# Octonion gate and up projections: three products per pair of components instead of four

## The diff under test

Components are paired (four pairs on each side). For a pair of outputs and a pair of inputs the four signed products become three: one product with the sum of the two inputs, which both outputs share, and one correction for each output. This is done for 8 of the 11 chunks; 3 chunks (`RC`) stay as they were. The shared product of two chunks is made in one bank (4 matmuls), copied by ScalarE to a second bank, and 4 corrections are added in each bank: two chunks of one matrix take 12 matmuls where they took 16. For each half, the 8 chunks of gate and up together take 96 matmuls where they took 128.

The sums of pairs are made by GpSimd and go through 64 small fp32 matmuls (`conv_sums`). The corrections need the components in another layout on the partitions: both halves' high and low parts are stored to a DRAM table and loaded back as pair tiles, by 8 stores and 32 loads for each half, issued by the SP queue. The tables get new forms, the down table's main part is made on GpSimd, and the second half's convolution moves into the first half's down products.

```diff
+            def by_pairs(half):
+                for part, made in enumerate((y0hi_done, y0lo_done)):
+                    sp.wait_ge(made, TPH * (half + 1))
+                    for r in range(R):
+                        sp.dma_start(y0_tab[half][:, r, :, part], plain[half][:, r, part].bitcast(F32)).then_inc(y0_out, 16)
+                sp.wait_ge(y0_out, 2 * R * 16 * (half + 1))
...
+                for apart in (1, 0):
+                    for bp in range(2):
+                        for e0 in range(2):
+                            e1 = e0 ^ apart
+                            first, last = NPAIR * bp + e0, NPAIR * bp + 2 + e1
+                            for r in range(R):
+                                sp.dma_start(by_pair[2 * OB * r:2 * OB * (r + 1), bp, e0, e1].bitcast(F32).rearrange("p w t -> p (w t)"),
+                                             y0_tab[half][first:last + 1:last - first, r].rearrange("k q w t -> k q (w t)")).then_inc(yt_in[apart], 16)
...
+            by_pairs(0)
...
             for j in range(NT):
+                if j == 2:
+                    by_pairs(1)
...
+            def conv_sums(pair):
...
+                for t in range(2):
+                    for n in range(NPT):
+                        for h in range(2):
+                            at = 2 * P * t + 2 * CH * n
+                            v = mm(SUM[pair][64 * h:64 * h + 64, at:at + 2 * CH].rearrange("p (g o) -> p g o", g=4), csum[:, (2 * pair + t) % TPH, n],
+                                   ident.rearrange("p (g r) -> p g r", g=4)[:, :, 2 * CH // 4 * h:2 * CH // 4 * (h + 1)], start=True, stop=True)
...
+            def shared(half, u):
...
+                for t in range(2):
+                    for part in range(2):
+                        v = mm(to[0][:], tk[:, u // 2, t, u % 2], sums[:, t, part], start=(t == 0 and part == 0), stop=(t == 1 and part == 1))
+                v.then_inc(k_mm, 1)
+            def corrections(half, u):
+                a, m = divmod(u, 2)
+                pe.wait_ge(k_done, TRIOS * half + u + 1)
+                for y_ in range(2):
...
+                    for bp in range(2):
+                        e = tile_of(a, y_, bp)
+                        pe.wait_ge(yt_in[e[0] ^ e[1]], 4 * R * 16 * (half + 1))
+                        for part in range(2):
+                            v = mm(RING[u % 3][y_][:], ty[:, a, y_, bp, m], by_pair[:, bp, e[0], e[1], part], start=False, stop=(bp == 1 and part == 1), skip_group_check=True)
+                    v.then_inc((g_mm, u_mm)[m], 1)
+            def by_trios(half, amid, after):
+                shared(half, 0)
+                for u in range(TRIOS):
+                    if u < TRIOS - 1:
+                        shared(half, u + 1)
...
+                    corrections(half, u)
...
+            def shared(half, u):
+                act.wait_ge(k_mm, TRIOS * half + u + 1)
+                nc.scalar.activation(RING[u % 3][1][:], RING[u % 3][0][:], ACT.Copy).then_inc(k_done, 1)
...
+            rest_hidden(2, 0, (2, 3))
+            by_trios(0, {u: ((table, 6 + 2 * u),) for u in range(5)}, {u: ((table, 7 + 2 * u),) for u in range(5)})
...
+            LATE = {0: ((7, late_conv, 0),), 1: ((0, across_conv, 4), (2, across_conv, 5), (3, across_conv, 6), (5, across_conv, 7)),
+                    2: ((0, conv_sums, 2), (3, conv_sums, 3))}
```

More of the change, by code:

```diff
@@ L81, with octonion_signs, pair_terms, tile_of @@
 WHOLE, THREE, TWO, ONE = 9, 14, 21, 32
+def octonion_signs():
+    sign = {(0, 0): (0, 1)}
+    for n in range(1, OCT):
+        sign[0, n] = sign[n, 0] = (n, 1)
+        sign[n, n] = (0, -1)
+    for t in ((1, 2, 3), (1, 4, 5), (1, 7, 6), (2, 4, 6), (2, 5, 7), (3, 4, 7), (3, 6, 5)):
+        for v in range(3):
+            p_, q_, r_ = t[v], t[(v + 1) % 3], t[(v + 2) % 3]
+            sign[p_, q_], sign[q_, p_] = (r_, 1), (r_, -1)
+    by_output = {}
+    for (j, n), (k, v) in sign.items():
+        assert k == j ^ n
+        by_output[k, n] = v
+    return by_output
+SIGN = octonion_signs()
+def pair_terms(a, b):
+    p_, q_ = 2 * (a ^ b), 2 * (a ^ b) + 1
+    s00, s01, s10, s11 = (SIGN[2 * a + i, 2 * b + j] for i in range(2) for j in range(2))
+    assert s00 * s01 * s10 * s11 == -1
+    if s00 == s11:
+        return {p_: s00}, (1, {q_: s01, p_: -s00}), (0, {q_: s10, p_: -s00})
+    return {q_: s01}, (0, {p_: s00, q_: -s01}), (1, {p_: s11, q_: -s01})
+def tile_of(a, y, bp):
+    return tuple(pair_terms(a, 2 * bp + s)[1 + y][0] for s in range(2))
 def pairs(rank, pos, n):
@@ L256, in put @@
                 return t
-        MB = R * HC * P * 4
-        YB = R * TOK * 4
-        r_w = region(EARLY * DC * D * 4)
[L261 to L266, removed]
+        RB = R * RC * P * 4
+        KB = NPAIR * 2 * 2 * MAIN * 4
+        YB = 8 * 2 * HALF * 4
+        SB = 2 * 2 * HALF * 4
+        TABLES = 2 * RB + 3 * KB + YB + SB
+        r_w = region(EARLY * DC * D * 4)
+        tables = Cursor(region(TABLES), TABLES)
+        rest_tab = [tables.put(f"rest{m}", [P, R, RC, P], F32R) for m in range(2)]
+        tk = tables.put("tk", [P, NPAIR, 2, 2, MAIN], F32R)
+        ty = tables.put("ty", [P, NPAIR, 2, 2, 2, MAIN], F32R)
+        by_pair = tables.put("by_pair", [P, 2, 2, 2, 2, HALF], F32R)
+        sums = tables.put("sums", [P, 2, 2, HALF], F32R)
         r_h = region(2 * HC * HALF * 4)
         hid = put("hid", [P, TPH, 2, HC, P], F32R, r_h)
-        md = own("md", [P, HC, D], F32R)
-        acc = own("acc", [P, NT, D], F32)
+        r_md = region(HC * D * 4)
+        md = put("md", [P, HC, D], F32R, r_md)
+        r_acc = region(NT * D * 4)
+        acc = put("acc", [P, NT, D], F32, r_acc)
+        plain = (put("plain0", [P, R, 2, HALF], F32R, r_acc), put("plain1", [P, R, 2, HALF], F32R, r_w))
         r_t = region(4 * D * 4)
@@ L299, in build_adaln_ffn @@
         wrep = wrep.rearrange("p (o k) -> p o k", k=KC)
[L300 to L303, removed]
-        xps = (xp_first, xp_second)
[L305 to L311, removed]
+        permk, permy, sgn = (of.bitcast(BF16) for of in split(kara[:], "kara"))
+        permk = permk.rearrange("p (a o) -> p a o", a=NPAIR)
+        permy = permy.rearrange("p (a y h o) -> p a y h o", a=NPAIR, y=2, h=2)
+        sgn = sgn.rearrange("p (i k) -> p i k", i=OCT)
+        mix_work = []
+        for half, at in enumerate((r_yt, r_t + 2 * D * 4)):
+            mix_work.append((put(f"prod{half}", [P, CH, KC], F32, at), put(f"aggt{half}", [P, CH], F32, at + CH * KC * 4)))
+        xps = (xp_first, xp_second)
+        convs = (put("convs", [P, 2, NPT, P], F32, r_yr), put("convs_late", [P, 2, NPT, P], F32, r_t))
+        ex = Cursor(r_w, EARLY * DC * D * 4 + TABLES)
         wbuf = [ex.put(f"wbuf{b}", [P, DC, D], F32) for b in range(MIDDLE)]
@@ L438, in tiles_of, with by_token, in_sums, from_sum @@
             return flat.rearrange("p (t o) -> p t o", o=P)
-        def by_token(y0, g):
-            return y0[:, :, P * g:P * (g + 1)].rearrange("p r (m o) -> p r m o", o=CH // 4)
+        def by_token(g, part):
+            t = g % TPH
+            return plain[g // TPH][:, :, part, P * t:P * (t + 1)].rearrange("p r (m o) -> p r m o", o=CH // 4)
         def from_across(t):
             return ACROSS[t][:].rearrange("p (m r o) -> p r m o", r=R, o=CH // 4)
[L448 to L454, removed]
+        def in_sums(pair, part):
+            return sums[:, :, part, 2 * P * (pair % 2):2 * P * (pair % 2 + 1)].rearrange("p t (m o) -> p t m o", o=CH // 4)
+        def from_sum(pair):
+            return SUM[pair][:].rearrange("p (m t o) -> p t m o", t=2, o=CH // 4)
+        def rest(of):
+            return of.rearrange("p (r c o) -> p r c o", r=R, o=OB)[:, :, MC:HC]
+        def main(of):
+            return of.rearrange("p (r c o) -> p r c o", r=R, o=OB)[:, :, 0:MC]
+        def chunk_bank(m, n):
+            c = n % HC
+            if c < RC:
+                return (G, UU)[m][n % 2]
+            a, y = divmod(c - RC, 2)
+            return RING[(2 * a + m) % 3][y]
+        def trio_chunks(u):
+            return RC + 2 * (u // 2) + 2
         ident = cf[:, C_ID:C_ID + P]
@@ L498, in recs_group, with table_parts @@
             return recs_in[g], 16 * len(rec_parts(g))
-        block = ctx.enter_context(nc.Block())
[L504 to L515, removed]
+        def table_parts(f):
+            of = FB[f % 2][:]
+            if f < MAIN_FILLS:
+                a, kind = divmod(f, 3)
+                to = tk[:, a].rearrange("p t m o -> p (t m o)") if kind == 0 else ty[:, a, kind - 1].rearrange("p b m o -> p (b m o)")
+                return to, of
+            kp = f - MAIN_FILLS
+            return (md[:, 0:RC, 2 * OUT8 * kp:2 * OUT8 * (kp + 1)].rearrange("p c (k d) -> p c k d", k=2),
+                    of[:, 0:2 * RC * OUT8].rearrange("p (k c d) -> p c k d", k=2, d=OUT8))
+        block = ctx.enter_context(nc.Block())
         @block.sync
@@ L625, in quantize_rest, with conv_sum, down_main @@
                 pool.wait_ge(low_done, 2 * i + 2)
```

(280 more changed lines are left out.)

476 lines of the change are left out of this document (192 added, 284 removed).

## The computation

```python
S_OCT = _oct_struct()                       # S[j, n, k] = +1, -1 or 0; k = j xor n
def oct_ternary_linear(xp, W):              # W: (8, 170, 64) for gate and up, (8, 64, 170) for down
    Wq = ternary_dequant(W)                 # scale * clip(round(W / scale), -1, 1)
    M = jnp.einsum('jik,jod->koid', S_OCT, Wq)
    return jnp.einsum('...id,koid->...ko', xp, M)
xp = x.reshape(B, T, 8, 64)                 # 1024 tokens of 512
gate = oct_ternary_linear(xp, w_gate).reshape(B, T, -1)
up = oct_ternary_linear(xp, w_up).reshape(B, T, -1)
h = jax.nn.silu(gate) * up
out = oct_ternary_linear(h.reshape(B, T, 8, 170), w_down).reshape(B, T, 512)
```

## The kernel as it stood

| | |
|---|---|
| time, median of 3 runs | 285.78 us |
| span of the profiled execution | 288.6 us |
| TensorE (PE) busy | 272.6 us, 94% |
| VectorE (DVE) busy | 140.3 us, 49% |
| ScalarE (ACT) busy | 77.1 us, 27% |
| GpSimd (POOL) busy | 70.0 us, 24% |
| DMA moved | 61.68 MB, mean 214 GB/s |

### One profiled run, no edit

How to read it: one execution, slowest core, us unless ns; L and a number is a source line. 1 busy time by engine, 2 the same in 40 slices (tenths; PEclk the granted TensorE clock), 3 DMA queues, 4 the chain that set the end, 5 groups by cost and what they waited for, 6 DMA issues and landing times.

```text
span 288.6 us, 4483 instructions
## 1 busy us (share of the span) xinstructions
PE 272.6 (94%) x1598; PEld 165.4 (57%) x1598; DVE 140.3 (49%) x402; ACT 77.1 (27%) x138; POOL 70.0 (24%) x69
## 2 busy tenths in 40 slices
PE   7878999999999999999999999997599999999994
PEld 3345677688877778788877774332133333333482
DVE  3367765766713342577331355410457241063795
ACT  2465654344111123333311112210001011112300
POOL 0531600000000000007422224457423444222310
PEclk9999999999999999999999999999599999999999
DMA  7999700000000100048019999637989999994947
GB/s 264 392 365 329 253 10 0 3 0 2 0 36 36 39 3 34 2 139 299 1 21 401 400 421 420 256 100 215 376 281 398 413 421 393 422 407 149 403 178 266
DMA packets 19302, 61.68 MB, mean 214 GB/s; under 512 B 4411, under 2 KB 6107, under 8 KB 14928
## 3 DMA queue, kind: packets, MB, share of 16 engines
q1 hardware_dynamic: 14368, 51.03, 46.3%
q0 software_dynamic: 3472, 7.81, 7.7%
q10 hardware_dynamic: 1440, 2.56, 2.4%
HBM read 54.63 MB, written 13.47 MB: 236 GB/s over the span
## 4 chain that ended last, share of the span: by engine, by line
PE 79%; DVE 8%; DMA 5%; another core or an unknown queue 4%; ACT 2%; issue 1%; SPq 0%; ACTq 0%; DVEq 0%; POOLq 0%
PE bank L1369 27%; PE bank L1520 21%; PE bank L1556 14%; DVE acc L1227 4%; PE bank L1493 3%; PE bank L1424 3%; DMA xp_first<-in_xp 3%; PE bank L1252 2%; PE bank L1445 2%; DVE acc L1232 2%; DMA wbuf<-r_tab 1%; PE bank L1431 1%; DMA r_tab<-res,recs 1%; PE bank L1314 1%
## 5 line engine op out<-in xcount | busy, mean ns | idle before, releaser
L1520 PE MATMUL bank<-wbuf,xT 128*32 128x512 f32 (+1 forms) x432 | 75.8, 607 | 5.7 <-DVE xT L1045 5.7
L1556 PE MATMUL bank<-md,hid 128*128 128x512 f32 x176 | 48.2, 414 | 0.0
L636 POOL DMA_INDIRECT slots<-kept,sid x16 | 15.9, 995 | 122.4 <-DVE sid L1009 119.3
L1520 PEld LDWEIGHTS bank<-wbuf,xT 128*32 128x32 f32 (+1 forms) x432 | 20.2, 124 | 44.0 <-issue 37.1
L1045 DVE COPY xT<-bank 128x512 f32<-128x512 f32 x20 | 13.8, 691 | 52.9 <-PE bank L1493 38.0
L1556 PEld LDWEIGHTS bank<-md,hid 128*128 128x128 f32 x176 | 31.7, 189 | 8.3 <-issue 2.9
L1369 PE MATMUL bank<-y0hi,mg 128*128 128x512 f32 x88 | 35.2, 412 | 0.6 <-ACT y0hi L711 0.6
L1369 PE MATMUL bank<-y0hi,mu 128*128 128x512 f32 x88 | 33.7, 396 | 0.7 <-DVE mu L907 0.7
L829 ACT ACTIVATE res<-bank,recs 128x512 f32<-128x512 f32 x20 | 13.7, 687 | 76.7 <-PE bank L1520 60.3
L1369 PE MATMUL bank<-y0lo,mg 128*128 128x512 f32 x88 | 33.7, 394 | 0.2 <-DVE y0lo L903 0.2
L1369 PE MATMUL bank<-y0lo,mu 128*128 128x512 f32 x88 | 33.6, 393 | 0.0
(11 more groups left out here) (198 smaller groups left out, 302.3 us busy)
## 6 DMA issues: line engine op xcount, KB each, us to landing
wbuf<-in_w SPq DMA_DIRECT2D x32, 1024.0 KB, 8.4
r_tab<-in_zero SPq DMA_DIRECT2D x1, 4096.0 KB, 25.5
wbuf<-r_tab SPq DMA_DIRECT2D x8, 512.0 KB, 6.7
acc<-in_x SPq DMA_DIRECT2D x1, 2048.0 KB, 14.9
y_tab<-yv SPq DMA_DIRECT2D x8, 256.0 KB
out<-acc ACTq DMA_DIRECT2D x8, 256.0 KB, 2.2
base<-in_base SPq DMA_DIRECT2D x3, 352.0 KB, 7.5
xp_first<-in_xp SPq DMA_DIRECT2D x1, 1040.0 KB, 7.3
```

The costliest lines, as they stand in the source:

```text
L636: pool.indirect_dma_start(out=slots, out_offset=bass.IndirectOffsetOnAxis(ap=sid[:, j, k:k + 1], axis=0), in_=rec[:, j, k], in_offset=None ...
L1520: v = mm(RS[t % 2][p0:p0 + w], xT[x_slot(t)][:, c, p0:p0 + w], wbuf[buffer(r)][:, c], start=(c == 0), stop=(c == DC - 1))
L1556: v = mm(DN[j % 2][:], hid[:, t, part, c], md[:, c], start=(c == 0 and part == 0), stop=(c == HC - 1 and part == 1))
```

## Forecast, written ahead of the run

TensorE was taken to bound the kernel where the change acts. Terms of -14.6 (matmuls), +5 (sums), -2 (start) and +5.5 us (waits) gave -6 us, so 280 us, range 274 to 287 us.

## Timing with the edit

The edit cost 45.1% of the run time.

The kernel became slower: 414.69 us (median of 4 runs, 413.41 to 415.59) against 285.68 us before (median of 4 runs), a ratio of 1.4515 (95% interval 1.4481 to 1.455). The forecast was 280 us.

What follows compares the result with a forecast made beforehand.

Steps and rivals of the forecast that it cites:

- the load priced by its issue: Pair loads of each half: 0.45 us of SP issue each, 14 us for 32, with 2 us of waiting allowed.
- should hide: Second half's store and reload of pair tiles: has over 20 us of other work to run behind, so no wait counted.
- the arithmetic, in sum: TensorE work: 64 matmuls removed, -14.6 us; sums of pairs, +5 us; new tables even with the old.
- a quicker start: Kernel start: VectorE no longer copies the up tables before the low parts, about 2 us back.
- half of the 7.0 us that the forecast named: 64 fp32 matmuls for sums: 7.0 us one by one, about half with two column groups side by side; put at 5 us.
- The other waits, for which 3.5 us were allowed: First half crowded by ScalarE work, tables and mixed kernels, 2 us; second convolution beside the down products, 1.5 us.
- the tables, put at nothing: New tables on TensorE: more matmuls, but narrow ones that can share the array, so even with the old.
- All behind it moves along: After the hidden chunks: weights, gathers and experts start from the chunks' end and shift with it.
- The way to a slower end that the forecast named: Pair loads 10 us late in first half, trios waiting on ScalarE in both: 289 us; chance of slower 0.20.

## Afterwards

### Why the prediction was wrong

**The main cause.** The change stores the convolution's output to DRAM and loads it back as pair tiles, by 32 loads of 128 KB for each half, and each load ran on two of the 16 DMA engines: 53 GB/s at a DMA share of 0.13, with two packets of 4 KB in flight at a time, where the expert weights reach 417 GB/s. The 4 MB of a half took about 85 us from the first issue (33.6 us) to the last landing (119.2 us; at 53 GB/s they would be 79 us, and other transfers ran beside the last of them), and TensorE stood still for them for 120.9 us in four waits. With the same number of loads of the same size, but 16 rows outermost instead of 2, the kernel took 340.74 us instead of 414.69 us, and the waits fell to 48.4 us, although each correction then had to wait for all 32 loads. With twice the number of loads at half the size, still with 2 outermost, the time was 417.06 us, so the number of issues is not it. With no relayout at all the waits were gone, and the second half's hidden chunks ended 8.6 us earlier than before the change.

The Trainium skill, in "DMA: Bandwidth & Descriptors", section "Why a DMA increments its semaphore by 16 and not by 1", says that a DMA takes the largest number of engines up to 16 that divides the slowest dimension, other than 1, of both its access patterns. For these loads, 2 and 32, it gives two engines; the share of 0.13 and the two packets in flight agree, though the profile doesn't show which engines worked.

**The step that failed: the load priced by its issue.** The forecast took 0.45 us of SP time for each of the 32 loads, put the first 16 loads near 37 us and the others near 44 us, and allowed 2 us of waiting. It never priced the transfer itself. The first landed at 76.7 us and the others at 119.2 us. The shape of the load stood in the diff: its first dimension has two components. The term was 2 us and measured 120.9 us. A small part of that was the start: the 8 stores had landed only at 33.5 us, and from there 32 issues of 0.45 us would have ended at 48 us.

**The second half's relayout "should hide".** It failed for the same cause. About 16 us of other work stood over it before the first correction and 14 us between its two waits, but it needed about 88 us, and waits of 27.2 and 31.0 us were left. With 16 rows outermost, and so all 16 engines, it still did not hide: one wait of 20.0 us, as 16 neighbouring partitions took in only 130 GB/s. When the rows were spread over every eighth partition, that wait fell to 7.6 us. In the first half, where the 8 stores and SP's issue come first, 16.0 us were left even so.

The Trainium skill's "SBUF — State Buffer", section "Door 1: The DMA port swizzle", states that partitions 0 to 15 reach 4 of 16 ports, with 104 GB/s measured for 1 MB there. The 130 GB/s of the loads into 16 neighbouring partitions are somewhat more, and no run here shows why; the 195 GB/s with the rows spread agree that it matters which partitions are written.

**What was right: the arithmetic, in sum.** 64 matmuls off at 0.228 us (14.6 us), sums of pairs, tables and a quicker start were forecast to make about 8 us less up to the end of the hidden chunks, if the waits for pair tiles are left out of the sum (-14.6 + 5 - 2 + 2 + 1.5 = -8.1 us). Without the relayout the second half's down products began at 136.92 us instead of 145.47 us, 8.6 us earlier. The sums of pairs cost 2.0 us in the first half and twice 1.08 us in the second, 4.2 us where 5 us were forecast (half of the 7.0 us that the forecast named would have been 3.5 us). The other waits, for which 3.5 us were allowed, came to 1.0 us more than before by what the profile lists for TensorE (3.1 against 2.1 us, from 18 us to the end of the chunks). With these two as measured the sum would be -11.4 us, so the rest, such as the tables, put at nothing, was off by 2.8 us in all: the closeness of the sum is partly luck, and no run separates the rest.

**"All behind it moves along" was wrong too.** Without the relayout the main loads of the expert weights began at 150.96 us, against 149.43 us before the change, although the chunks had ended 8.6 us earlier. The order of the experts is now made beside the fourth of the eight trios (a trio: the shared product and the two corrections for two chunks of gate or up), and without the relayout GpSimd stored the first half's routing records from 135.2 us on where it had begun at 130.6 us; SP reads the records before it loads the weights. So the chunks' gain did not reach the weights. What the whole kernel would take with a free relayout stays open, since that run routed its tokens otherwise. An estimate: from those loads on, the kernel took 132.6 to 139.2 us before the change, after it, and with 16 rows outermost, so the span would be 284 to 290 us, against 288.6 us before.

**Where the time went.** From the start to the second half's down products the change lost 119.2 us (145.47 to 264.66 us): 120.9 us of waits, less 8.6 us of arithmetic, and 6.9 us more. Most of those are the clock: while TensorE stood, its granted clock fell to 0.50, the lower of its two levels (1.2 of 2.4 GHz), and the eight corrections after each wait took 3.4 to 3.75 us where they take 2.0 us at full clock, 6.1 us in four places. From there to the main weight loads it lost 10.1 us more (14.1 us, from 264.66 to 278.73 us, where 4.0 us passed before and 14.0 us without the relayout, so this is the late routing records and not the loads), and the rest of the kernel took 4.2 us less (135.0 against 139.2 us), in all the 125.1 us between the two spans.

The way to a slower end that the forecast named, loads 10 us late in the first half and trios waiting on ScalarE, had the right place for its first part and far too little of it, and the second part did not come: without the relayout no correction waited for ScalarE's copy.

### What to carry to other kernels

Price a DMA by its access patterns before counting its issues: look at the outermost dimension on both sides, and at which partitions the destination has (16 neighbours took in less here than 16 spread ones), and divide the bytes by the rate that those allow. A relayout through DRAM in small blocks can be far from the rate that large loads of the same kernel show (53 against 417 GB/s here). When a stage is shortened, check that what starts the next stage (here the routing records) also comes earlier.

### What the runs showed of the hardware

- 32 loads with an outermost dimension of 2 moved 53 GB/s at a DMA share of 0.13; with 16 rows into 16 neighbouring partitions 130 GB/s at a share of 1.00; with 16 rows into every eighth partition 195 GB/s at a share of 0.66. A DMA share of 1.00 did not mean full rate: a 4 KB packet took 0.52 to 0.55 us into the 16 neighbours and 0.16 us into the spread partitions, and its engine was shown busy all that time.
- SP's issue time of a DMA grew from 0.6 us for the first loads to 2.3 us for most of the later ones, at the pace at which the two engines drained them; with half the bytes in each load it was 1.17 us. A long issue in the SP queue was back-pressure there (SP held up by loads not yet moved), not the cost of the instruction.
- The granted clock fell to 0.50 during the long waits (0.50 from 100 to 119 us). Over the 3.4 to 3.75 us of the first eight corrections behind the four waits it was 0.50 to 0.58, and in the next group of corrections 1.00.
